# A graph network's edge passes: one column of some blocks fetched row by row, with addresses from registers

### Which function is being tuned?

```python
def reference(x, src, dst, edge_attr_16, edge_type_8, edge_weight, edge_weight1, node_type_4, ...):
    ...
    def _L0_gnn_ref(x, ntype, etype, src, dst, Wk, Wq, Wv, Wa, rel_att, rel_msg, rel_pri):
        ...
        ke, qe, ve = (k[src], q[dst], v[src])
        ...
        a = (kw * qw).sum(-1) * rel_pri[:, etype].T / sqrt_d
        amax = jax.ops.segment_max(a, dst, num_segments=n)
        ex = jnp.exp(a - amax[dst])
        ...
        h = jax.ops.segment_sum(m * alpha[:, :, None], dst, num_segments=n)
        ...
    def _L1_gnn_ref(v, pre_w, Wa, att_w, Wg, gate_w, src, dst):
        ...
            z_src = z[src]
            ...
            h = jax.ops.segment_sum(alpha[:, None] * z_src, dst, num_segments=N)
            pw = pre_w * v[src]
            gate_proj = pw @ Wg
            max_feat = jax.ops.segment_max(gate_proj, dst, num_segments=N)
            ...
    def _L3_gnn_ref(x, edge_attr, edge_index, W1, b1, W2, b2, W3, b3):
        ...
        def conv(h, W, b):
            m = jnp.concatenate([h[dst], h[src], edge_attr], axis=1) @ W + b
            return jax.ops.segment_sum(m, dst, num_segments=n_nodes)
        h = jax.nn.relu(conv(x, W1, b1))
        h = jax.nn.relu(conv(h, W2, b2))
        return conv(h, W3, b3)
    edge_index = jnp.stack([src, dst])
    h = jnp.maximum(_layernorm(x, axis=-1), 0.0)
    x = x + _L0_gnn_ref(h, ...)
    h = jnp.maximum(_layernorm(x, axis=-1), 0.0)
    x = x + _L1_gnn_ref(h, ...)
    h = jnp.maximum(_layernorm(x, axis=-1), 0.0)
    x = x + _L2_gnn_ref(h, src, dst, edge_weight, L2_gnn_coeff, 0)
    h = jnp.maximum(_layernorm(x, axis=-1), 0.0)
    x = x + _L3_gnn_ref(h, ...)
    return x
```

### What was edited?

In the last column of a block, 128 rows are fetched one by one instead of by an indirect gather, for some of the first 64 blocks: 2 in 5 in the attention pass and the gated pass, 3 in 4 in the convolutions. `aided` says which blocks. Three lists of byte offsets of rows (`g.lists`, one for each kind of table) are made by VectorE in the first phase. `fetch_rows` loads 16 offsets from a list into registers and issues 16 DMAs of one row each. In the first two passes SyncE does all 128 rows, half of them one block earlier than the others; there the blocks have three buffers instead of two. In the convolutions SyncE does 80 rows and ScalarE 48. Each block's rows count on one of four semaphores, and the consumer waits for that too.

```diff
@@ -24,6 +24,7 @@
 F16 = mybir.dt.float16
 I32 = mybir.dt.int32
 U32 = mybir.dt.uint32
+U8 = mybir.dt.uint8
 
 P = 128
 N = 12500
@@ -76,6 +77,11 @@
 BATCH = 3
 UNIT = 8
 ARENA = 25600
+LISTED = 64
+LOADS = 16
+ATT_SHARE = (2, 5)
+CONV_SHARE = (3, 4)
+SP_ROWS = 80
 SEG = 32
 SEGS = -(-J // SEG)
 JP = SEGS * SEG
@@ -132,6 +138,7 @@
     g.pre = sb("pre", [P, J])
     g.src = sb("src", [P, J], I32)
     g.spread = sb("spread", [P, J])
+    g.lists = sb("lists", [P, 3, LISTED], I32)
     g.first = sb("first", [P, 1], I32)
     g.fix = sb("fix", [P, 1], I32)
     g.start_i = sb("start_i", [P, T], I32)
@@ -279,6 +286,7 @@
 
 
     sem = lambda n: new_sem(nc, ctx, "fp_" + n)
+    s_listed = sem("listed")
     s_pad, s_din, s_xin, s_ein, s_w, s_wlate, s_wconv, s_zero = map(sem, (
         "pad", "dst_in", "x_in", "edges_in", "weights_in", "late_weights_in", "conv_weights_in", "zeroed"))
     s_const, s_dst, s_prep, s_diff, s_oh, s_samp, s_less, s_taken, s_seg = map(sem, (
@@ -362,6 +370,7 @@
     tb[1], over = view(g, over, 2, ET, 2 * D)
     assert over <= steps_at + PART * PARTS // 2 + PART + -(-PART // 2)
     src, idx8 = g.src[:, :], g.spread[:, :].bitcast(I32)
+    scaled = g.spread_poly[:, 0:3 * LISTED].bitcast(I32).rearrange("p (a b) -> p a b", b=LISTED)
     mean, var, rstd, ends, start, has = (g.small[:, k, :] for k in (0, 1, 2, 3, 6, 7))
     tab = g.tab0.rearrange("(p t e) c -> t p (e c)", t=T, e=ET)
     q_tab = g.q_tab.rearrange("(p t) f -> p t f", t=T)
@@ -791,13 +800,22 @@
             dve.wait_ge(s_ein, 16 * 10)
             v.tensor_tensor(g.keep[:, 0:1], dst[:, 0:1], prev, ALU.is_equal)
             v.tensor_tensor(g.keep[:, 1:J], dst[:, 1:J], dst[:, 0:J - 1], ALU.is_equal).then_inc(s_all, 1)
-            v.scalar_tensor_tensor(out=idx8, in0=src, scalar=float(ET), in1=idx8, op0=ALU.mult, op1=ALU.add)
+            v.scalar_tensor_tensor(out=idx8, in0=src, scalar=float(ET), in1=idx8, op0=ALU.mult, op1=ALU.add)\
+             .then_inc(s_listed, 1)
             dve.wait_ge(s_all, 1)
             v.tensor_scalar(g.pen[:, :], g.keep[:, :], 1.0, BIG, ALU.subtract, ALU.mult)
             v.tensor_reduce(f[:, 7:8], g.keep[:, :], AX, ALU.min).then_inc(s_all, 1)
             v.memset(g.allT[:, :], 0.0).then_inc(s_all, 1)
             dve.wait_ge(s_all, 3)
             v.tensor_scalar(g.allT[:, :], g.allT[:, :], f[:, 7:8], None, ALU.add).then_inc(s_all, 1)
+            dve.wait_ge(s_listed, 1)
+            for x, (of, width) in enumerate(((idx8, 2 * D), (src, G1), (src, D))):
+                column = of.rearrange("p (c j) -> p c j", j=C)[:, 0:LISTED, C - 1]
+                ins = v.tensor_scalar(scaled[:, x, :], column, 4.0 * width, None, ALU.mult)
+            ins.then_inc(s_listed, 1)
+            dve.wait_ge(s_listed, 2)
+            for x in range(3):
+                v.transpose(g.lists[:, x, :], scaled[:, x, :])
 
             with dve.Fori(3, MIDDLE) as i:
                 body(i, GROUP)
@@ -854,12 +872,42 @@
             v.tensor_copy(g.a2row[:, :], ps_w[:, 260:260 + D])
 
 
-def gather_columns(pool, table, idx, rows, s_gath, s_rows):
-
+def aided(c, share):
+
+    num, den = share
+    return int(c < LISTED and (c + 1) * num // den > c * num // den)
+
+def gathered(c, share, ring):
+
+    return 16 * sum(C - aided(x, share) for x in range(c % ring, c + 1, ring))
+
+def side_of(c, share):
+
+    n = sum(aided(x, share) for x in range(c))
+    return n % 4, (n // 4 + 1) * 16 * P
+
+def fetch_rows(nc, eng, engine, row_list, table, c, chunks, dest, signal):
+
+    size = dest.shape[-1] * 4
+    flat = table.rearrange("n f -> (n f)").bitcast(U8)
+    for k in chunks:
+        p = k * LOADS
+        at = p % 32 + c // 32 * 32
+        _, values = nc.values_load_multi_w_load_instructions(
+            row_list[p // 32 * 32 + c % 32:p // 32 * 32 + c % 32 + 1, at:at + LOADS], engines=[engine], min_val=0,
+            max_val=(table.shape[0] - 1) * size,
+            skip_runtime_bounds_check_because="byte offsets of the rows that the indirect gathers use too")
+        for x, value in enumerate(values):
+            eng.dma_start(dest[p + x:p + x + 1, C - 1, :].bitcast(U8), flat[bass.ds(value, size)].unsqueeze(0))\
+               .then_inc(signal, 16)
+
+def gather_columns(pool, table, idx, rows, s_gath, s_rows, share):
+
+    ring = len(rows)
     for c in range(NC):
-        b = c % 2
-        wait(pool, s_rows, c - 1)
-        for j in range(C):
+        b = c % ring
+        wait(pool, s_rows, c - ring + 1)
+        for j in range(C - aided(c, share)):
             at = c * C + j
             pool.indirect_dma_start(out=rows[b][:, j, :], out_offset=None, in_=table,
                                     in_offset=bass.IndirectOffsetOnAxis(ap=idx[:, at:at + 1].bitcast(U32), axis=0))\
@@ -885,12 +933,13 @@
         "init", "q_taken", "q_spread", "products", "scores", "maxima", "diffs", "exp_args", "exps", "first_half",
         "second_exps", "weighted", "rows"))
     s_qin, s_st, s_copied, s_chained, s_cm, s_qc = map(sem, ("q_in", "stored", "copied", "chained", "carried", "q_carried"))
-    s_gath = [pool_sem(g, f"gathered{b}") for b in range(2)]
+    s_gath = [pool_sem(g, f"gathered{b}") for b in range(3)]
+    s_side = [sem(f"side{n}") for n in range(4)]
     s_first = pool_sem(g, "first")
     s_flags, s_den = sem("flags"), sem("weights")
     at = 0
-    kvr = [None] * 2
-    for b in range(2):
+    kvr = [None] * 3
+    for b in range(3):
         kvr[b], at = view(g, at, C, 2 * D)
     qin, at = view(g, at, C, D)
     out, at = view(g, at, C, R0)
@@ -916,13 +965,19 @@
             pool.indirect_dma_start(out=mix[:, :, :].rearrange("p f j -> p (f j)")[:, 0:D], out_offset=None, in_=g.q_tab,
                                     in_offset=bass.IndirectOffsetOnAxis(ap=g.first[:, 0:1].bitcast(U32), axis=0))\
                 .then_inc(s_first, 16)
-            gather_columns(pool, g.tab0, g.spread, kvr, s_gath, s_wtd)
+            gather_columns(pool, g.tab0, g.spread, kvr, s_gath, s_wtd, ATT_SHARE)
 
         @block.sync
         def _(sp):
             for c in range(NC):
                 wait(sp, s_qt, c)
                 sp.dma_start(qin, q_rows[:, c * C:c * C + C, :]).then_inc(s_qin, 16)
+                for later in (0, 1):
+                    if aided(c + later, ATT_SHARE):
+                        wait(sp, s_wtd, c + later - 2)
+                        chunks = range(0, P // LOADS // 2) if later else range(P // LOADS // 2 if c else 0, P // LOADS)
+                        fetch_rows(nc, sp, mybir.EngineType.SP, g.lists[:, 0, :], g.tab0, c + later, chunks,
+                                   kvr[(c + later) % 3], s_side[side_of(c + later, ATT_SHARE)[0]])
                 if c:
                     wait(sp, s_copied, c)
                     sp.dma_start(dest[:, (c - 1) * C:c * C, 0:R0], out).then_inc(s_st, 16)
@@ -978,7 +1033,7 @@
             for c in range(NC):
                 b, cols = c % 2, slice(c * C, c * C + C)
                 old = ends[:, 1 - b, :]
-                kv = kvr[b]
+                kv = kvr[c % 3]
                 if c:
                     v.tensor_copy(old, out[:, C - 1, D:R0]).then_inc(s_cm, 1)
 
@@ -992,7 +1047,10 @@
                     v.tensor_tensor_scan(out=work[:, :], data0=keep[:, :], data1=qts[:, x * HF * C1:(x + 1) * HF * C1],
                                          initial=0.0, op0=ALU.mult, op1=ALU.add).then_inc(s_qe, 1)
                     if x == 0:
-                        dve.wait_ge(s_gath[b], (c // 2 + 1) * 16 * C)
+                        dve.wait_ge(s_gath[c % 3], gathered(c, ATT_SHARE, 3))
+                        if aided(c, ATT_SHARE):
+                            slot, full = side_of(c, ATT_SHARE)
+                            dve.wait_ge(s_side[slot], full)
                     dve.wait_ge(s_qe, n)
                     v.tensor_copy(qt[:, fs, 0], works[:, :, C]).then_inc(s_qc, 1)
                     v.tensor_tensor(kv[:, :, fs], kv[:, :, fs], works[:, :, 1:C1].rearrange("p f j -> p j f"), ALU.mult)\
@@ -1411,10 +1469,11 @@
         "init", "scores", "maxima", "diffs", "exp_args", "exps", "weighted", "rows"))
     s_st = [sem("stored" + str(b)) for b in range(2)]
     s_st, s_copied, s_chained, s_cm = map(sem, ("stored", "copied", "chained", "carried"))
-    s_gath = [pool_sem(g, f"gathered{b}") for b in range(2)]
+    s_gath = [pool_sem(g, f"gathered{b}") for b in range(3)]
+    s_side = [sem(f"side{n}") for n in range(4)]
     at = 0
-    rin = [None] * 2
-    for b in range(2):
+    rin = [None] * 3
+    for b in range(3):
         rin[b], at = view(g, at, C, G1)
     out, at = view(g, at, C, R1)
     peak, at = view(g, at, D, C1)
@@ -1441,13 +1500,20 @@
             pool.indirect_dma_start(out=fv, out_offset=None, in_=g.s_tab,
                                     in_offset=bass.IndirectOffsetOnAxis(ap=g.first[:, 0:1].bitcast(U32), axis=0))\
                 .then_inc(s_first, 16)
-            gather_columns(pool, g.tab1, g.src, rin, s_gath, s_wtd)
```

(39 more changed lines are left out.)

### What does the profiler show before the change?

One profiled execution on the slowest core, in us unless ns is written; L12 is line 12 of the kernel. 1 busy time (PEld: TensorE's weight loads), 2 busy tenths in 40 slices (PEclk: granted clock), 3 DMA queues, 4 the chain that ended last, 5 costly groups with the idle time before them and its releaser, 6 DMA issues. The chain is left out here.

```text
span 13242.4 us, 37433 instructions
## 1 busy us (share of the span) xinstructions
PE 1352.0 (10%) x6735; PEld 1005.3 (8%) x6735; DVE 4015.6 (30%) x5472; ACT 3476.7 (26%) x4561; POOL 9106.3 (69%) x8728
## 2 busy tenths in 40 slices
PE   5200000020000000395000000200000000000000
PEld 3100000010000000273000000200000000000000
DVE  2255555544445544695111111011111101111110
ACT  2333223312222222375232222122211212221121
POOL 3677777767777776402777777577777767777776
PEclk7655555555555555697555555555555555555555
DMA  7333333313333333001222222111111111111111
GB/s 277 133 97 97 98 95 95 100 34 90 98 95 94 94 99 81 14 1 32 61 58 61 58 58 60 40 50 46 49 46 46 49 39 50 46 49 46 46 49 42
DMA packets 404823, 919.05 MB, mean 69 GB/s; under 512 B 171046, under 2 KB 195277, under 8 KB 389496
## 3 DMA queue, kind: packets, MB, share of 16 engines
q0 software_dynamic: 278944, 386.91, 13.3%
q1 hardware_dynamic: 121832, 529.42, 10.9%
q10 hardware_dynamic: 3824, 0.50, 0.0%
HBM read 456.45 MB, written 459.77 MB: 69 GB/s over the span
## 5 line engine op out<-in xcount | busy, mean ns | idle before, releaser
L864 POOL DMA_INDIRECT arena<-tab,src x6256 | 6549.8, 1047 | 2894.4 <-issue 2101.0
L2244 DVE TENSOR_TENSOR_SCAN arena<-cv_keep,arena 128x768 f32<-128x768 f32 (+1 forms) x476 | 752.0, 1627 | 5757.2 <-issue 4526.3
L864 POOL DMA_INDIRECT arena<-tab,spread x1564 | 1644.1, 1051 | 518.5 <-issue 518.5
L2106 ACT COPY arena<-arena 128x1472 f32<-128x1472 f32 x204 | 545.3, 2673 | 3003.9 <-DMA arena<-tab,src 3003.9
L2111 ACT COPY arena<-arena 128x1472 f32<-128x1472 f32 (+1 forms) x204 | 588.3, 2884 | 551.8 <-DVE arena L2244 431.2
L1089 PE MATMUL e_t<-ident,arena 128*68 128x128 f32 (+1 forms) x2 | 0.8, 397 | 4433.5 <-PEq L1433 2223.3
L2168 PE MATMUL cv_t<-ident,arena 128*81 128x128 f32 (+1 forms) x294 | 137.9, 469 | 2917.7 <-ACT arena L2118 1528.3
L2105 ACT COPY arena<-arena 128x368 f32<-128x368 f32 x68 | 55.3, 813 | 1353.7 <-issue 1325.1
L2182 PE MATMUL cv_t<-ident,arena 128*64 128x128 f32 (+1 forms) x3 | 1.3, 425 | 3391.1 <-ACT arena L2111 3391.1
L951 ACT ACTIVATE ae_prob<-arena 128x92 f32<-128x92 f32 x68 | 17.1, 251 | 1228.8 <-remote 1152.7
L1089 PEld LDWEIGHTS e_t<-ident,arena 128*68 128x68 f32 (+1 forms) x2 | 0.3, 134 | 4433.9 <-issue 4433.9
(11 more groups left out here) (370 smaller groups left out, 6943.0 us busy)
## 6 DMA issues: line engine op xcount, KB each, us to landing
rows<-arena SPq DMA_DIRECT2D x68, 1506.5 KB
arena<-tab,src POOLq DMA_INDIRECT x6256
rows3b<-arena SPq DMA_DIRECT2D x136, 736.0 KB
rows<-arena SPq DMA_DIRECT2D x68, 920.0 KB
rows<-arena SPq DMA_DIRECT2D x68, 828.0 KB
tab<-arena SPq DMA_DIRECT2D x49, 1024.0 KB
q_start<-arena SPq DMA_DIRECT2D x32, 1564.0 KB
arena<-q_start SPq DMA_DIRECT2D x68, 736.0 KB
```

The costliest lines, as they stand in the source:

```text
L864: pool.indirect_dma_start(out=rows[b][:, j, :], out_offset=None, in_=table, in_offset=bass.IndirectOffsetOnAxis(ap=idx[:, at:at + 1].bitca ...
L2106: nc.scalar.copy(chain[:, 0:D, 1:C1], rin[b].rearrange("p j f -> p f j")).then_inc(s_in, 1)
L2244: ins = v.tensor_tensor_scan(out=part, data0=keep[:, 0:(f1 - f0) * C1], data1=part, initial=0.0, op0=ALU.mult, op1=ALU.add)
```

### What were the times without the change?

| | |
|---|---|
| time, median of 3 | 11906.45 us (11904.4 to 11907.6) |
| profiled execution: span | 13242.4 us |
| GpSimd (POOL) busy | 9106.3 us, 69% |
| VectorE (DVE) busy | 4015.6 us, 30% |
| ScalarE (ACT) busy | 3476.7 us, 26% |
| TensorE (PE) busy | 1352.0 us, 10% |
| HBM traffic | 69 GB/s over the span |

### Faster or slower?

The edit saved 1.2% of the run time.

With the change the kernel takes 11762.33 us (11757.73 to 11763.22) against 11906.87 us before: a ratio of 0.9878 (95% interval 0.9864 to 0.9892), 144.5 us faster.

What follows compares the result with a forecast made beforehand. The prediction took GpSimd's gathers to bound the five edge passes: 11906 less 220 us for 194 gathers left out, plus 30 us given back, made 11716, or 11715 us, 8 times in 10 between 11640 and 11900.

Steps and rivals of the forecast that it cites:

- Gathers bound the passes: In the five passes over the edges, all 7820 GpSimd gathers lie on the path, at 1.25 to 1.4 us each.
- What 194 gathers are worth: Gathers left out across the five passes save 243 to 272 us profiled, about 220 to 245 unprofiled; 220 taken.
- What is given back: Over the kernel, 30 us lost to gathers slowed by small transfers, late stores and three lists made in the first phase.
- with little left: In a convolution block, SyncE's 60 rows take 21 to 27 us and still fit, nearly filling the block.
- the prediction's term for slowed gathers: Gathers slowed by the small transfers: part of 30 us given back, together with late stores and the lists.
- The price of a row: On SyncE, issuing one row costs an estimated 0.35 to 0.45 us, register work included.
- The way to the slower side: At 0.55 us a row, SyncE paces 192 convolution blocks, 33 against 29 us; kernel near 12,600 us; slower 0.14.
- The third buffer: In the first two passes, the added buffer frees nothing, as GpSimd doesn't wait for buffers.

### Why was the prediction right, and where its sum was off?

**Gathers bound the passes: right.** GpSimd issued an indirect gather every 1.25 us and in a second profile of the kernel before (the first was of a disturbed execution) it never stood idle for more than 0.3 us between two gathers of a pass. Where nothing else became slower, each gather left out gave just that: 25 fewer gave 31.1 and 29.9 us in the attention and the gated pass, and 32 fewer gave 39.6 us in the first convolution when only one block in two was fetched row by row. This is the main cause of the 144.5 us.

**What 194 gathers are worth: sized too small, from a wrong scaling.** The prediction took 1.25 to 1.4 us from the profile and multiplied by 0.90, as the profiled span of 13242 us was longer than the time of 11906 us, and came to 220 us. But the excess wasn't spread evenly: in that disturbed execution some gathers took longer, to a mean of 1.383 us from one to the next, while the median distance stayed at 1.25 to 1.26 us in four of the five passes. The second profile has a span of 11902.6 us and 1.248 us. The term is 194 x 1.25 = 242 us, unscaled.

**What is given back: the step that failed.** The prediction gave back 30 us, for slowed gathers, late stores and the lists. It was about 95 us (242 - 147.5), and mostly of another kind. A gather itself took 944 ns before and after. The lists cost little: the first gather starts at 391.1 us instead of 389.9. What was lost is idle time of GpSimd in the convolutions: 50.3 us of waits for buffers, all in the first one, and 41.3 us of pauses inside blocks, in all three. Some 3 us are spread too thin to name.

GpSimd may fill a buffer again only after ScalarE has copied the old block out of it, and ScalarE does so only after that block's rows have landed. That chain came late because of SyncE. The prediction said that SyncE's rows, 21 to 27 us a block, fit "with little left"; they don't fit in the first convolution. There SyncE needs about 37.2 us for a block with 80 rows, three loads of edge attributes and a store, and 4.6 us for the fourth: 116.2 us in four blocks on average, 29.0 us a block, against 27.8 us of gathers (28.7 us before the change). The pass took 1953.7 us after 1951.1 us: the 60 us that its 48 gathers would bring were gone. The lag builds up: the first wait of over 2 us for a buffer stands before the 28th of the 68 blocks. Leaving out SyncE's rows there (and only those) brought the kernel to 11708.67 us and ended every wait for a buffer; leaving out ScalarE's alone brought it only to 11749.93 us, and 44.8 us of waits stayed.

In the other two convolutions, without attribute loads, SyncE keeps up. Its queue in the second one,

```profile
8319.47 0.38 SPq L2148 DMA_DIRECT2D rows3b<-arena  x1
8322.63 32.53 SPq L901 DMA_DIRECT2D arena<-tab  x80
8355.21 0.38 SPq L2148 DMA_DIRECT2D rows3b<-arena  x1
```

shows two stores 35.7 us apart with 80 rows between them, 0.41 us each within the group and 0.45 us from store to store. ScalarE's copy had freed the buffer of every block at least 18.9 us before the block's first gather started, so no gather there waited for a buffer, and neither SyncE nor ScalarE can have held GpSimd up in that way. What these passes lack of their 60 us (they won 44.0 and 45.1) is the pauses: 13 in each, 15.3 and 14.4 us. One of them, with the copy that had freed the buffer, and the block's first gather before it:

```profile
8302.89 2.67 ACT L2190 COPY arena<-arena 128x1472 f32<-128x1472 f32 x1 [14.31 <-DMA arena<-tab]
...
8330.25 0.94 POOL L912 DMA_INDIRECT arena<-tab,src  x1 [0.31 <-issue]
8333.20 0.94 POOL L912 DMA_INDIRECT arena<-tab,src  x1 [2.00 <-issue]
```

The pauses stand every 111 or 112 gathers, at the second or third gather of every fifth block. They were in every convolution with three blocks in four fetched row by row, in the first one also when only SyncE's or only ScalarE's rows were left (13 pauses each time, 11.0 us with ScalarE's alone, 8.4 us with SyncE's alone), and in none with one block in two, with no such block, or in the first two passes with two in five. What makes them stays open; it may be what the prediction's term for slowed gathers stood for, but no run shows that the small transfers cause them.

**The price of a row: right.** Estimated 0.35 to 0.45 us with the register work, measured 0.41, and 0.45 with a store and what follows it. The error lay in setting 60 rows a block against a block of 29 us: it left out SyncE's other work, which brought the average block of the first convolution to 29.0 us, and the block itself had become slimmer, 27.8 us. At 48 columns a miss of 1.2 us a block was enough to lose the pass's whole gain.

**The way to the slower side** (SyncE paces the convolutions) was the right mechanism, and happened in the first convolution alone, at 29.0 us a block instead of the 33 us that it assumed. How steep the slope is was shown by giving each engine 64 rows in the first convolution: ScalarE then needs 38.0 us for such a block, and that pass alone took 2118.9 us and undid the whole gain (11919.0 us).

**Why ScalarE's 31 us a block didn't bound it.** In the first convolution ScalarE, with 48 rows at 0.42 us, is over the 27.8 us in three blocks of four, but the fourth takes it only about 12 us when it waits for nothing: some 105 us in four against 111 us of gathers. It was late because in that fourth block it waited 11.80 us for SyncE's rows and couldn't catch up. GpSimd's releaser in the trace is ScalarE's copy; the cause is one step behind it.

**The third buffer** in the first two passes: GpSimd did not wait for buffers there before or after; what the passes would do with two wasn't tried.

### What carries over to other kernels?

Work moved off a bottleneck engine is worth its time there only while every engine that takes it stays under the new, shorter period, with all that the engine does already: add up each engine over a full cycle of the pattern (here four blocks), and choose the share by that sum. That sum doesn't cover everything: here the pauses inside blocks took another quarter of the gain in two passes in which every engine kept up. Here one block in two in the first convolution was better than three in four (11719.71 against 11762.33 us). When a trace names an engine as the releaser, look what that engine waited for in the block before; when it names none, compare the time at which the buffer came free with the gather that came late, before calling it a wait for the buffer; and when a profiled span differs much from the measured time, take a second profile before scaling by the ratio.

### What did the runs show of the hardware?

- DMAs of one row with the address in a register follow each other every 0.33 us in the queues of SyncE and of ScalarE, and the load of 16 addresses into registers before every 16 of them takes 1.26 us on SyncE and 1.31 us on ScalarE (medians in the profile after). Together that is 0.39 to 0.41 us a row on SyncE and 0.40 to 0.43 us on ScalarE, and 0.45 us with one store in 80 rows. GpSimd's indirect gather fetches 128 rows in 1.25 us, be they of 256, 512 or 520 bytes: row by row the same column costs 50 to 57 us of issuing engines. The Trainium skill, in "DMA: Bandwidth & Descriptors", section "SWDGE vs HWDGE vs iDMA", calls the hardware path of SyncE and ScalarE the one with "faster setup but less flexible"; for one transfer against one gather that agrees (0.33 against 1.25 us from issue to issue), and for a column of 128 rows it turns round.
- Beside 24,832 additional small transfers a gather stayed at 944 ns; between gathers there were new pauses of 0.6 to 2.9 us, 35 in all, in the three passes with three blocks in four fetched row by row. Their cause is open. The Trainium skill says in the same section that VectorE can, in its two-port mode, lock GpSimd out of the memory where it writes its descriptors, and that the hardware path is immune. In the undisturbed profiles gathers beside VectorE's scans keep their 1.25 us; which mode VectorE's instructions ran in, no trace here shows. In the disturbed profile gathers were slow with VectorE idle as well (1.05 us busy on average in the attention pass, 1.08 us beside its scans), and what disturbed it stays open.
- TensorE's granted clock stayed at half (0.50, the 1.2 GHz level) through the passes over the edges, before and after; TensorE was busy at most 97 us of a pass.
